# Mixture-of-experts layer beside attention on 8 cores: 384 places an expert and 21 token-stationary blocks in place of 512 places and 7 extra passes, whole rows scattered, heads copied out of PSUM

### Which function is being tuned?

```python
xn = layernorm(x)                                   # x: 4 x 2048 x 2048
q, k, v = heads(xn @ Wq.T), heads(xn @ Wk.T), heads(xn @ Wv.T)   # 32 heads of 64
c = cumsum(log_sigmoid(xn @ Wf.T + bf))
p = softmax(causal(q @ k.T / 8 + c[:, :, :, None] - c[:, :, None, :]))
attn = (p @ v) @ Wo.T
scores = softmax(xn @ Wg.T)                         # 16 experts in 4 groups
# the best 2 groups, then the best 4 experts in them; combine = their scores
h = silu(xn @ W1[e].T) * (xn @ W3[e].T)             # 2048 -> 1408, for each expert e
y = sum_e combine[t, e] * (h @ W2[e].T)             # 1408 -> 2048
z = silu(xn @ Ws1.T) * (xn @ Ws3.T) @ Ws2.T         # shared, 2816 wide
out = x + attn + y + z
```

### Which lines change?

- Each expert has 384 places (three tiles of 128). What lies beyond goes to 21 blocks of 128 tokens, each cut into 14 pieces: two of transposes, six of W1 and W3, two of transposes, four of W2. In a block the tokens are stationary and the weights are the moving operand, 128 columns if the block is empty. The 294 pieces are spread over the 192 places between the products of the 16 expert passes. All ten weight tiles of a block go through one buffer, `wbl`.
- Tiles of W1 and W3 are twice as large, in three buffers; W2 has two. Five experts are cast ahead instead of six.
- Outputs are collected to whole rows of 2048 in three buffers and scattered once a tile.
- A head is copied from PSUM to SBUF, which frees the accumulator, and divided from there; the projections' copies of the pairs from the third on go from VectorE to ScalarE.
- In the shared stage three buffers take the gathered rows, and the output is stored in four column parts as each is done. At the start the transposes wait for the identity alone, which is loaded first.

```diff
-NOV = 7
-CAP = 512
+NG = 6
+CAP = 384
+NT3 = 3
+NB = 21
+PIECES = 14
...
-NPRE = 6
+NPRE = 5
...
+    avs = sb1("avs", [128, NQ], F32)
...
-    w13 = [nc.alloc_sbuf_tensor(f"w13_{i}", [128, 4096], BF16) for i in range(4)]
-    w2s = [nc.alloc_sbuf_tensor(f"w2s_{i}", [128, NI * 512], BF16) for i in range(3)]
-    silu = [nc.alloc_sbuf_tensor(f"silu{i}", [128, 512], F32) for i in range(2)]
...
+    xgb = sb2("xgb", [128, D], BF16)
+    xT = sb2("xT", [128, ND * CAP], BF16)
+    hT = sb2("hT", [128, NI * CAP], BF16)
+    xTb = sb2("xTb", [128, D], BF16)
+    hbt = sb2("hbt", [128, INTER], BF16)
+    hTb = sb2("hTb", [128, INTER], BF16)
+    ysb = [sb2(f"ysb{i}", [128, D], F32) for i in range(NT3)]
+    ysbb = sb2("ysbb", [128, D], F32)
+    wbl = sb2("wbl", [128, 8192], BF16)
...
+    yg = [w13[2][:, 0:4096].bitcast(F32), w13[2][:, 4096:8192].bitcast(F32), yg2[:]]
...
-    PRE = [0, 2, 5, 8, 10, 13]
-    it_of = {j: i for i, (k, j) in enumerate(ITS) if k == "E"}
-
-    def w13_src(n):
-        ex, i = divmod(n, NI)
-        return w13c_d[PRE.index(ex) * NI + i] if ex in PRE else w13h_d[n]
+    PRE = [0, 3, 6, 9, 12]
...
+    def blocks_at(it, j):
+        s, n = it * 12 + j, NB * PIECES
+        return [divmod(k, PIECES) for k in range(s * n // (12 * NE), (s + 1) * n // (12 * NE))]
...
+        e.dma_start(identb[:], identb_d[:]).then_inc(d_id, 16)
...
-        e.wait_ge(v_y, 64)
-        for tt in range(8):
-            e.dma_start(out_d[tt * 128:(tt + 1) * 128, :],
-                        acc3[:, tt * D:(tt + 1) * D]).then_inc(d_out, 16)
-        e.wait_ge(d_out, 128)
+        for q in range(4):
+            for tt in range(8):
+                e.wait_ge(v_y, 32 + q * 8 + tt + 1)
+                e.dma_start(out_d[tt * 128:(tt + 1) * 128, q * 512:(q + 1) * 512],
+                            acc3[:, tt * D + q * 512:tt * D + (q + 1) * 512]).then_inc(d_out, 16)
+        e.wait_ge(d_out, 512)
...
-                for _ in range(2):
+                for _ in range(2 if p <= 10 else 1):
...
+        def load_block(b, k):
+            if k < NG:
                 e.indirect_dma_start(
-                    xg[t][:], None, xnd_d[:],
-                    bass.IndirectOffsetOnAxis(ap=glm[:, col:col + 1], axis=0),
-                    bounds_check=toptok, oob_is_err=False).then_inc(d_xg[t], 16)
+                    wbl[:], None, w13r_d[:],
+                    bass.IndirectOffsetOnAxis(ap=o13[:, b * NG + k:b * NG + k + 1], axis=0),
+                    bounds_check=top13, oob_is_err=False).then_inc(d_wbl, 16)
+            else:
+                col = b * 4 + k - NG
+                e.indirect_dma_start(
+                    wbl[:, 0:NI * 512], None, w2r_d[:],
+                    bass.IndirectOffsetOnAxis(ap=o2[:, col:col + 1], axis=0),
+                    bounds_check=top2, oob_is_err=False).then_inc(d_wbl, 16)
+
+        def scatter(src, col, sem):
+            e.indirect_dma_start(
+                y_d[:], bass.IndirectOffsetOnAxis(ap=ysi[:, col:col + 1], axis=0),
+                src, None, bounds_check=topy, oob_is_err=False).then_inc(sem, 16)
+
+        n_tr = 0
+
+        def block_piece(b, k):
+            nonlocal n_tr
+            if k in (0, 1, 8, 9):
+                n_tr += 1
+                if k == 1 and b + 1 < NB:
+                    e.wait_ge(p_tr, n_tr)
+                    gather_block(b + 1)
+                return
+            m = k - 2 if k < 8 else k - 4
+            if b * 10 + m + 1 < NB * 10:
+                e.wait_ge(p_bl, b * 10 + m + 1)
+                load_block(b + (m == 9), (m + 1) % 10)
+            if k == 13:
+                e.wait_ge(v_bc, b * 10 + 10)
+                scatter(ysbb[:], NE * NT3 + b, d_ysb)
...
             for q in range(4):
-                for t in range(4):
-                    u = (it * 4 + q) * 4 + t
-                    e.wait_ge(v_yc, u + 1)
-                    col = slot_of(it) * 16 + t * 4 + q
-                    e.indirect_dma_start(
-                        y4_d[:], bass.IndirectOffsetOnAxis(ap=ysi[:, col:col + 1], axis=0),
-                        ysb[u % 4][:], None, bounds_check=topys, oob_is_err=False).then_inc(d_ys[u % 4], 16)
-                e.wait_ge(p_yu, (it * 4 + q + 1) * 4)
-                if ITS[it][0] == "E":
-                    load_main2()
-                else:
-                    load_ov2()
-
-        for b in range(4):
-            e.wait_ge(d_ys[b], 16 * (NIT2 * 4))
+                for t in range(NT3):
+                    u = q * NT3 + t
+                    if q == 3:
+                        e.wait_ge(v_yc, it * 12 + u + 1)
+                        scatter(ysb[t][:], it * NT3 + t, d_ys[t])
+                    if t == NT3 - 1:
+                        m = it * 4 + q + 2
+                        if m // 4 not in PRE:
+                            e.wait_ge(p_yu, (it * 4 + q + 1) * NT3)
+                            load2(m)
+                    if u % 2 == 1:
+                        if it + 1 < NE:
+                            n_tr += 1
+                            if u == 3:
+                                e.wait_ge(p_tr, n_tr)
+                                gather(it * NT3 + 5)
+                        for b, k in blocks_at(it, NG + u // 2):
+                            block_piece(b, k)
...
+        def gather_y(c):
+            k, j = divmod(c, 8)
+            if c >= 3:
+                e.wait_ge(v_cmb, c - 2)
+            e.indirect_dma_start(
+                yg[c % 3], None, y_d[:], bass.IndirectOffsetOnAxis(ap=sl4[:, j * 4 + k:j * 4 + k + 1], axis=0),
+                bounds_check=topy, oob_is_err=False).then_inc(d_yg[c % 3], 16)
...
-                e.wait_ge(v_nrm, n // NS)
+                e.wait_ge(v_ac, n // NS)
...
+                    e.move_shape([shp[j]], [((one, ext[j]), (one, one), (one, one), (one, one))])
+            if k in (2, 10):
+                e.wait_ge(a_tr, n_tr)
+            if n_bl:
+                e.wait_ge(v_bc, n_bl)
+            n_bl += 1
+            e.wait_ge(d_wbl, 16 * n_bl)
+            if k < 8:
+                w = 512 if k < 7 else 256
+                sr = shp[4 if k < 7 else 5]
+                for c in range(ND):
+                    mm = e.matmul(bkb[:, 0:w].shape_from_register(sr), xTb[:, c * 128:(c + 1) * 128],
+                                  wbl[:, c * w:(c + 1) * w].shape_from_register(sr),
+                                  start=(c == 0), stop=(c == ND - 1))
+            else:
+                for i in range(NI):
+                    mm = e.matmul(bkb.shape_from_register(shp[4]), hTb[:, i * 128:(i + 1) * 128],
+                                  wbl[:, i * 512:(i + 1) * 512].shape_from_register(shp[4]),
+                                  start=(i == 0), stop=(i == NI - 1))
+            mm.then_inc(p_bl, 1)
...
-        def normalize(p, h):
-            k = 2 * p + h
+        for k in range(2 * NPAIR):
+            p, h = divmod(k, 2)
+            vs, ss = slice(h * 64, h * 64 + 64), slice(64 - h * 64, 128 - h * 64)
             e.wait_ge(p_av, NS * (k + 1))
-            vs, ss = slice(h * 64, h * 64 + 64), slice(64 - h * 64, 128 - h * 64)
-            e.reciprocal(rc[vs, :], avp[ss, :]).then_inc(v_li, 1)
+            if k >= 1:
+                e.wait_ge(v_nrm, k)
+            e.tensor_copy(avs[:], avp).then_inc(v_ac, 1)
+            e.wait_ge(v_ac, k + 1)
+            e.reciprocal(rc[vs, :], avs[ss, :]).then_inc(v_li, 1)
             e.wait_ge(v_li, k + 1)
-            e.tensor_tensor(afm[vs, p * NQ:(p + 1) * NQ], avp[vs, :], rc[vs, :], op=OP.mult).then_inc(v_nrm, 1)
-
-        for p in range(NPAIR):
-            for i in range(2 * NS):
-                if 0 < p < NPAIR - 1:
-                    for k in halves_of(i):
-                        if k % 2 == 1:
-                            proj_out(p + 1, k // 2)
-                if i % NS == NS - 1:
-                    normalize(p, i // NS)
+            e.tensor_tensor(afm[vs, p * NQ:(p + 1) * NQ], avs[vs, :], rc[vs, :], op=OP.mult).then_inc(v_nrm, 1)
...
+                if q == 0 and b:
+                    e.wait_ge(d_ysb, 16 * b)
+                e.tensor_copy(ysbb[:, q * 512:(q + 1) * 512], bkb).then_inc(v_bc, 1)
...
+                    block_piece(b, k)
             for q in range(4):
-                for t in range(4):
-                    u = (it * 4 + q) * 4 + t
-                    e.wait_ge(p_yu, u + 1)
-                    if u >= 4:
-                        e.wait_ge(d_ys[u % 4], 16 * (u // 4))
-                    e.tensor_copy(ysb[u % 4][:], yb[u % 2]).then_inc(v_yc, 1)
+                for t in range(NT3):
+                    uu = (it * 4 + q) * NT3 + t
+                    e.wait_ge(p_yu, uu + 1)
+                    if q == 0 and it:
+                        e.wait_ge(d_ys[t], 16 * it)
+                    e.tensor_copy(ysb[t][:, q * 512:(q + 1) * 512], yb[uu % 2]).then_inc(v_yc, 1)
+                    u = q * NT3 + t
+                    if u % 2 == 1:
```

(243 more changed lines are left out.)

439 lines of the change are left out of this document (178 added, 261 removed).

### What did one profiled run look like?

One profiled execution on the slowest core, in us unless ns is written; L12 is line 12 of the kernel. 1 busy time (PEld: TensorE's weight loads), 2 busy tenths in 40 slices (PEclk: granted clock), 3 DMA queues, 4 the chain that ended last, 5 costly groups with the idle time before them and its releaser, 6 DMA issues.

```text
span 4462.7 us, 55367 instructions; the slowest of 8 cores (4282.6 to 4462.7 us)
## 1 busy us (share of the span) xinstructions
PE 3180.3 (71%) x24659; PEld 2106.6 (47%) x24774; DVE 1132.3 (25%) x1413; ACT 792.3 (18%) x1014; POOL 1004.2 (23%) x1136
## 2 busy tenths in 40 slices
PE   2568888877879666675676677677657766767987
PEld 2435555544544445544455455455445554323433
DVE  3353343333332212112121112121111111123222
ACT  5422222222230111111111111111111111000000
POOL 0001101000000124325235234253252342211000
PEclk7779988988889788888887888888878888988999
DMA  5689999999995594594792964937927849965532
GB/s 146 118 98 118 116 117 115 117 115 116 115 125 153 197 169 117 136 166 67 152 213 48 169 151 104 178 91 167 165 38 185 184 69 163 180 184 143 116 104 89
DMA packets 216300, 592.95 MB, mean 133 GB/s; under 512 B 78304, under 2 KB 78688, under 8 KB 194304
## 3 DMA queue, kind: packets, MB, share of 16 engines
q0 software_dynamic: 193552, 429.43, 61.9%
q1 hardware_dynamic: 22512, 160.00, 10.7%
HBM read 1152.92 MB, written 221.71 MB: 308 GB/s over the span
## 4 chain that ended last, share of the span: by engine, by line
DMA 47%; PE 32%; DVE 7%; another core or an unknown queue 5%; issue 3%; POOL 2%; ACT 2%; SPq 0%; DVEq 0%; POOLq 0%; ACTq 0%
DMA w13c<-w13h 13%; DMA y_rows<-ysb,ysi 11%; DMA w<-w13h 10%; PE SA L749 6%; PE SB L756 6%; DMA yg<-y_rows,sl 5%; PE SA L772 4%; DMA w2c<-w2h 3%; PE SA L712 3%; DMA w13o<-w13h,o 2%; PE SB L607 2%; PE SB L772 2%; DVE acc L1121 2%; PE SA L817 2%
## 5 line engine op out<-in xcount | busy, mean ns | idle before, releaser
L749 PE MATMUL SA<-xT,w 128*128 128x0 bf16 x2816 | 400.9, 304 | 254.5 <-DMA w<-w13h 209.9
L521 POOL DMA_INDIRECT y_rows<-ysb,ysi x368 | 367.0, 997 | 748.2 <-DVE ysb L1109 687.8
L1101 DVE TENSOR_TENSOR hT<-SB,silu 128x512 bf16<-128x512 f32 x253 | 175.0, 692 | 1141.0 <-PE SB L756 1049.3
L749 PEld LDWEIGHTS SA<-xT,w 128*128 128x128 bf16 x2816 | 297.5, 108 | 327.8 <-DMA w<-w13h 228.7
L772 PE MATMUL SA<-w2s,hT 128*128 128x0 bf16 x1408 | 299.9, 368 | 206.8 <-DVE ysb L1109 194.2
L1233 ACT ACTIVATE pt<-SA 128x768 bf16<-128x768 f32 (+5 forms) x384 | 304.0, 810 | 796.3 <-PE SA L664 795.9
L756 PE MATMUL SB<-xT,w 128*128 128x0 bf16 x2816 | 353.2, 281 | 1.5 <-issue 1.5
L1251 ACT ACTIVATE silu<-SA 128x512 f32<-128x512 f32 x253 | 151.1, 597 | 1062.3 <-PE SA L749 1017.5
L756 PEld LDWEIGHTS SB<-xT,w 128*128 128x128 bf16 x2816 | 285.5, 101 | 45.9 <-issue 2.7
L1109 DVE COPY ysb<-SA 128x512 f32<-128x512 f32 x184 | 127.2, 691 | 654.5 <-DMA y_rows<-ysb,ysi 323.1
L772 PEld LDWEIGHTS SA<-w2s,hT 128*128 128x128 bf16 x1408 | 129.9, 106 | 336.0 <-DVE ysb L1109 199.8
(11 more groups left out here) (211 smaller groups left out, 4283.5 us busy)
## 6 DMA issues: line engine op xcount, KB each, us to landing
w<-w13h POOLq DMA_DIRECT2D x132, 1024.0 KB, 20.6
w13c<-w13h POOLq DMA_DIRECT2D x66, 1024.0 KB, 32.4
w<-w13c SPq DMA_DIRECT2D x66, 1024.0 KB, 6.5
w2s<-w2h POOLq DMA_DIRECT2D x48, 1408.0 KB
w2c<-w2h POOLq DMA_DIRECT2D x24, 1408.0 KB, 40.4
w2s<-w2c SPq DMA_DIRECT2D x24, 1408.0 KB
pnl<-wqkv_p POOLq DMA_DIRECT2D x96, 256.0 KB, 31.3
xf<-x_all SPq DMA_DIRECT2D x16, 1024.0 KB, 6.3
```

The lines of the kernel that those rows point to most:

```text
L521: e.indirect_dma_start(y4_d[:], bass.IndirectOffsetOnAxis(ap=ysi[:, col:col + 1], axis=0), ysb[u % 4][:], None, bounds_check=topys, oob_is ...
L749: mm = e.matmul(h1b[n % 2].shape_from_register(shp[0]), wt[:, c * 128:(c + 1) * 128], xT[:, c * CAP:(c + 1) * CAP].shape_from_register(shp ...
L1101: e.tensor_tensor(hT[:, i * CAP:(i + 1) * CAP], h3b[n % 2], silu[n % 2][:], op=OP.mult).then_inc(v_mul, 1)
```

### What were the times without the change?

| what | us |
|---|---|
| median of 3 runs (lowest, highest) | 4447.6 (4442.9, 4459.5) |
| the profiled execution, its own time | 4464.7 |
| its span, slowest core (core 1) | 4462.7 |
| spans of the 8 cores | 4282.6 to 4462.7 |
| busy: TensorE / VectorE / ScalarE / Pool | 3180.3 / 1132.3 / 792.3 / 1004.2 |
| attention, from its first division to Wo | 300 to 1361 |
| the last cast ahead lands | 1245 |
| Wo projection | 1361 to 1473 |
| routed stage | 1478 to 3868 |
| shared stage and output | 3868 to 4463 |

### What did the forecast say?

The routed stage was taken as the main cost, 2390 of 4463 us with TensorE idle about a third, falling to 2000. Sum: 4448 - 390 (routed) - 110 (attention) - 90 (shared) - 15 (start) = 3843, stated as 3830 us, range 3660 to 4050.

### What happened to the run time?

Run time went down by 2.9%.

| | before | after |
|---|---|---|
| median of 10 runs (lowest, highest), us | 4463.3 (4441.1, 4614.3) | 4331.4 (4289.4, 4572.8) |
| the profiled execution, its own time / span, us | 4464.7 / 4462.7 | 4298.2 / 4296.5 |
| spans of the 8 cores, us | 4282.6 to 4462.7 | 4241.8 to 4296.5 |
| ratio after to before | | 0.9706, 95% interval 0.9660 to 0.9751 |

The kernel is faster by 2.9%, where 3830 us and 14% were predicted. Ratios, and times of single executions set beside them, come from executions in which no die was over 1% longer than the other at a lower granted clock, while medians and highest times can include the others.

A forecast was written before the change was run, and what follows sets the result against it.

The forecast's parts named there:

- The empty overflow passes, the fourth tile and the output buffers: Routed stage: removing seven overflow passes saves some 600 us, the empty fourth tile 56 us, the wait for output buffers 194 us.
- the blocks' products: Routed stage, added work: 21 blocks of 140 matmuls at 80 ns, 235 us.
- the 100 us taken off for overlap: Routed stage: about 100 us less because overlap fills gaps inside expert passes, giving 2000 us instead of 2100.
- The block loads: Routed stage: 210 loads through one weight buffer, behind casts in the Pool queue, 1 us exposed on average, 200 us added.
- a slow ending: Routed stage: each of 210 block loads stalls TensorE 6.7 us, 1407 us instead of 200, about 5040 us; slower 0.03.
- All 210 us of waits for W1 and W3 kept, 75 us more lost: Routed stage: one expert fewer cast ahead and casting nearer its limit, so 210 us of waits stay and 75 us come.
- Start and attention: Start gives 15 us; attention gains 110 us, division waits falling from 157 to about 40 us, casts from 90 to 75.
- Shared stage: Shared stage: gathers through one buffer paced VectorE; three buffers and earlier stores give 90 us.

### Why the prediction missed

The change made the kernel 2.9% faster (4331 us against 4463), and 3830 us were forecast. The main cause of the small gain: TensorE stood 881 us before block products for loads that move nothing. Each goes into the Pool queue's DMA behind the casts of the experts' weights, and its single buffer lets it be issued only when the previous block product has ended. With those loads left out the kernel took 3628 us. Cut to 512 declared elements a row in place of 8192 or 5632, with one buffer as before, they left it at 4278 us; the same cut loads issued three products earlier, into four small tiles, brought 3641 to 3663 us.

**The empty overflow passes, the fourth tile and the output buffers (600 + 56 + 194 us off).** Right as a sum. The forecast's terms for the routed stage, without the one for block loads, add up to 1800 us, and with the loads left out the stage took 1798 us. That it is so close is in part luck. Inside the sum the blocks' products kept TensorE busy 135 + 66 us, against 235 us forecast; the waits for casts took 237 us on two kinds of tile, against 285 us; and the 100 us taken off for overlap was a guess that no run isolates. The overflow passes, the fourth tile and the output buffers were not tried one by one.

**The block loads (210 at 1 us exposed, 200 us).** This is the step that failed: they cost 881 us, 881 / 210 = 4.2 us each. The prediction saw both parts, one buffer and a place behind casts that land after 20.6 us, and then set 1 us without working it out. The profile before pointed at more: a load issued at one block product is needed at the next. There are 210 such products in a stage of 2390 us, about 2390 / 210 = 11 us apart, and a cast took a median of 20.6 us to land, so by this estimate a load right behind one would come some 9 us late. In the changed kernel TensorE stood 7.1 us on average before a product whose load had one cast newly ahead of it, 13.1 us with two, and 1.1 us with none. The forecast also named a slow ending in which every load stalls TensorE by 6.7 us, about 5040 us in all. That was the right kind of stall, with a size taken from another transfer, and it overshot; 4.2 us is nearer to it than to 1 us.

The Trainium skill, page "DMA: Bandwidth & Descriptors", section "🔬 Queues, rings and completion order", says that a DMA's semaphore increment is a strongly ordered write, which lands only after every earlier write from that DMA engine. The trace agrees: loads without data took 14.8 and 10.5 us behind casts and 2.15 us with nothing new ahead. Whether a load was held by this ordering or by the casts' transfers that stood before its own on the engines, no run here separates.

**All 210 us of waits for W1 and W3 kept, 75 us more lost.** These two terms missed as well, and the other way. In the changed kernel the waits are gone (6.8 us before W1, none of it for weights): the waits for block loads, further down the same queue, had already covered them. DMA engines were busy 63% of the stage, so casts were no limit there. The waits come back when the block loads are left out, 131 us for W1 and W3 and 106 us for W2, and with the blocks left out altogether they are 217 and 188 us.

**Start and attention (15 + 110 us).** Near: the routed stage began 118 us earlier, against 125 us forecast. The wait of a head's first product for the division, 157 us before, is 9.6 us for the copy out of PSUM; waits for projection panels rose from 38.5 to 126 us, so part was given back. The copies' move to ScalarE and the fewer casts ahead were not tried apart.

**Shared stage (90 us).** Right in direction, 129 us measured (595 to 466 us): TensorE was busy 451 of 466 us, against 480 of 595 before. The three buffers and the earlier stores were not tried apart.

### What carries over to other kernels?

An empty transfer is not free when it shares a queue with large ones: here three such loads took 15 and 10 us behind casts and 2 us with none newly ahead. So ask of each load how long before its use it can be issued, and set that beside the time that the transfers ahead of it take to land. A wait that comes late in a queue hides those that stood before it: the 210 us of waits for W1 and W3 vanished while the stage grew by 80 us, so a wait missing from the list isn't a gain until the stage is shorter. Filler work spread between products needs loads with more lead than the queue's backlog: with the empty loads issued one block product earlier the kernel gained 473 us, with three about 620.

### What did the runs show of the hardware?

- An indirect load whose rows are all out of bounds still goes through the queue. These lines are of the changed kernel and of the one in which the block loads are left out:

```profile
DMA packets 182058, 575.33 MB, mean 134 GB/s; under 512 B 50240, under 2 KB 50496, under 8 KB 162128
```

```profile
DMA packets 151815, 575.18 MB, mean 159 GB/s; under 512 B 20000, under 2 KB 20256, under 8 KB 131888
```

  The 210 loads are 30,240 packets under 512 bytes, 144 each, and 0.15 MB together. The Trainium skill, page "DMA: Bandwidth & Descriptors", section "🔬 The descriptor swizzle", counts 9 write descriptors on each of 16 engines for a transfer of 1 MiB to 128 partitions, eight for data and one for completion. That is the same 144.

- The profile's count of memory reads goes by what these instructions declare, not by what moves. These lines are of the changed kernel and of the one whose block loads declare 512 elements a row in place of 8192 or 5632:

```profile
HBM read 1652.14 MB, written 180.29 MB: 426 GB/s over the span
```

```profile
HBM read 936.49 MB, written 180.29 MB: 261 GB/s over the span
```

  The difference of 715.7 MB is just the cut in declared size (126 x 128 x 7680 x 4 bytes and 84 x 128 x 5120 x 4 bytes), while the 182,058 packets and the 575.33 MB moved stayed the same and the waits nearly so (881 and 862 us).

- The clock went down with the waits. In the routed stage the granted clock was a mean of 0.79 of full speed with the block loads, TensorE being busy 60% of it, and 0.91 without them, at 77%; in the shared stage, at 97%, it was 0.99. The same products took a mean of 122.7 ns of busy time each with the loads (1479.44 us over 12,054 recorded) and 114.3 ns without (1381.55 us over 12,088). So of the 703 us some 100 us, an estimate from these two means, are TensorE's work itself getting faster between its two levels, 1.2 and 2.4 GHz.
